# First mixture of experts: the down product with token slots as output rows, and its bias added on VectorE from resident rows

## The diff under test

The down product of the first mixture takes the hidden slots as the stationary operand and the weights as the moving one, so that slots come out as rows: sixteen matmul instructions of 128 columns instead of eight of 256 (each f32 matmul is two instructions in the trace). The two transposes and outT go. The down bias leaves the weights' scratch (its load of 4 byte pieces goes as well); all eight bias rows are loaded once into all partitions, 512 KB, ahead of the first block's loads. VectorE reads the block's expert into a register and adds that expert's row to both halves; ScalarE multiplies by the token's weight.

```diff
-        scratch_0, ... = expert_scratch_0(nc, sem, w1_0, b1_0, w2_0, b2_0)
+        scratch_0, ... = expert_scratch_0(nc, sem, w1_0, b1_0, w2_0)

 expert_scratch_0:
-    width = F0 + F0 + F0 // P + 1
+    width = F0 + F0 + F0 // P
...
-        pool.dma_start(scratch[:, width - 1:width], b2_0.rearrange("e (f a) -> (e f) a", a=1), ...)

 expert_blocks(..., scratch_landed, bias_dram):
-    outT = [sb(f"outT{j}", [P, BS]) for j in range(2)] if not gated else None
+    bias_rows = sb("bias_rows", [P, NEXP * D]) if not gated else None
+    added = [sb(f"added{j}", [P, 2, D]) for j in range(2)] if not gated else None
...
-    p_out = [ps(f"p_out{j}", [P, 2 * BS])[:, 0:BS] for j in range(2)] if not gated else None
-    p_back = [ps(f"p_back{j}", [P, 4, D]) for j in range(2 if gated else 1)]
+    p_back = [ps(f"p_back{j}", [P, 4, D]) for j in range(2)]
-    BACK = 1 if gated else 2
+    DONE = 1 if gated else 2

 SyncE:
-                    sp.wait_ge(outT_ready if not gated else back_made, b - RING + 1)
+                    sp.wait_ge(back_made, b - RING + 1)
...
+        if not gated:
+            sp.dma_start(bias_rows[:], bias_dram...broadcast_to([P, NEXP * D])).then_inc(bias_in, 16)
         over_blocks(sp, steps)

 TensorE, for block b-1 (and, before, the transposes of block b-2):
+                pe.wait_ge(hidden_ready, b if gated else n_up * b)
+                if exists(b - 3): pe.wait_ge(result_ready, 2 * (b - 2)) if gated else pe.wait_ge(added_ready, b - 2)
+                for h in range(2):
                     for c in range(n_down):
-                        pe.wait_ge(hidden_ready, n_up * (b - 1) + c + 1)
-                        made = nc.tensor.matmul(p_out[k], weights[n][:, (n_up + c) * P:(n_up + c + 1) * P], hidden[k][:, c, :],
+                        made = nc.tensor.matmul(p_back[k][:, h, :], hidden[k][:, c, h * P:(h + 1) * P],
+                                                weights[n][:, (n_up + c) * P:(n_up + c + 1) * P],
                                                 start=c == 0, stop=c == n_down - 1)
-                    made.then_inc(out_made, 1)
-            if exists(b - 2) and not gated:
-                pe.wait_ge(outT_ready, b - 1)
-                if exists(b - 3):
-                    pe.wait_ge(result_ready, 2 * (b - 2))
-                for h in range(2):
-                    made = nc.tensor.transpose(p_back[0][:, h, :], outT[j][:, h * P:(h + 1) * P], ident[:])
                 made.then_inc(back_made, 1)

 ScalarE, at the end of step b:
-                    act.wait_ge(out_made, b)
...
-                    nc.scalar.activation(outT[k][:], p_out[k], ACT.Identity, bias=weights[n][:, width - 1:width])
+                    act.wait_ge(added_ready, b - 1)
...
+                for h in range(2):
+                    nc.scalar.activation(result[n % 4][:, h, :], p_back[k][:, h, :] if gated else added[k][:, h, :], ACT.Copy,
+                                         scale=rows[n][:, h, D + 1:D + 2]).then_inc(result_ready, 1)

 VectorE, at the end of step b (padding now of block b-1, before of b-2):
-                    vec.wait_ge(back_made, b - BACK + 1)
...
-                    for h in range(2):
-                        nc.vector.tensor_scalar(result[m][:, h, :], p_back[0][:, h, :],
-                                                rows[n][:, h, D + 1:D + 2], None, ALU.mult).then_inc(result_ready, 1)
+                    whose = vec.value_load(tables["starts"][0:1, bass.ds(b - 1, 1), 1], min_val=0, max_val=(NEXP - 1) * P)
+                    vec.wait_ge(back_made, b)
+                    if exists(b - 3):
+                        vec.wait_ge(result_ready, 2 * (b - 2))
+                    nc.vector.tensor_tensor(added[k][:], p_back[k][:, 0:2, :],
+                                            bias_rows[:, bass.ds(whose, D)].unsqueeze(1).broadcast_to([P, 2, D]), ALU.add)
...
+        if not gated:
+            vec.wait_ge(bias_in, 16)
         over_blocks(vec, steps)

 GpSimd:
-            c = b - BACK
+            c = b - 1
```

More of the change, by code:

```diff
@@ L437, in build @@
         pairs_dram = nc.dram_tensor("pairs_dram", (2 * TOK, D), F32, kind="Internal").ap()
-        scratch_0, scratch_landed, scratch_on_sync, scratch_on_pool = expert_scratch_0(nc, sem, w1_0, b1_0, w2_0, b2_0)
+        scratch_0, scratch_landed, scratch_on_sync, scratch_on_pool = expert_scratch_0(nc, sem, w1_0, b1_0, w2_0)
         with stage_semaphores(nc) as stage_sem, ExitStack() as inner:
@@ L444, in build @@
         with stage_semaphores(nc) as stage_sem, ExitStack() as inner:
-            experts_0(nc, stage_sem, scratch_0, scratch_landed, consts, tables, rows_dram, pairs_dram, x_sb, ident, stats)
+            experts_0(nc, stage_sem, scratch_0, scratch_landed, b2_0, consts, tables, rows_dram, pairs_dram, x_sb, ident, stats)
         with stage_semaphores(nc) as stage_sem, ExitStack() as inner:
@@ L1056, in new_factors, with expert_scratch_0 @@
     return on_vector, on_scalar
-def expert_scratch_0(nc, new_sem, w1_0, b1_0, w2_0, b2_0):
-    width = F0 + F0 + F0 // P + 1
+def expert_scratch_0(nc, new_sem, w1_0, b1_0, w2_0):
+    width = F0 + F0 + F0 // P
     scratch = nc.dram_tensor("m0_weights_dram", (E0 * P, width), F32, kind="Internal").ap()
@@ L1075, in on_pool @@
                            allow_slow_non_contiguous=True).then_inc(biases_loaded, 16)
-        pool.dma_start(scratch[:, width - 1:width], b2_0.rearrange("e (f a) -> (e f) a", a=1),
-                       allow_slow_non_contiguous=True).then_inc(biases_loaded, 16)
     def landed(sp):
         sp.wait_ge(loaded, 16 * (E0 + 1))
-        sp.wait_ge(biases_loaded, 16 * (E0 + 1))
+        sp.wait_ge(biases_loaded, 16 * E0)
     return scratch, landed, on_sync, on_pool
@@ L1430, in _, with expert_blocks @@
         step(nc.vector.tensor_scalar(tables["starts"][:, :, 1], of_block[:], float(P), None, ALU.mult))
-def expert_blocks(nc, stack, new_sem, tag, gated, weights_dram, rows_dram, out_dram, tables, slot_id, ident, scratch_landed):
+def expert_blocks(nc, stack, new_sem, tag, gated, weights_dram, rows_dram, out_dram, tables, slot_id, ident, scratch_landed, bias_dram):
     width = weights_dram.shape[1]
@@ L1474, in expert_blocks @@
     up_made, silu_ready, hidden_ready = sem("up_made"), sem("silu_ready"), sem("hidden_ready")
-    out_made, outT_ready, back_made = sem("out_made"), sem("outT_ready"), sem("back_made")
+    back_made, added_ready, bias_in = sem("back_made"), sem("added_ready"), sem("bias_in")
     targets = [sb(f"targets{i}", [P, 2], I32) for i in range(4)]
@@ L1516, in steps @@
                 sp.dma_start(weights[i][:], weights_dram[bass.ds(whose, P), :]).then_inc(weights_in[i], 16)
+        if not gated:
+            sp.dma_start(bias_rows[:], bias_dram.rearrange("e f -> (e f)").rearrange("(a n) -> a n", a=1).broadcast_to([P, NEXP * D])).then_inc(bias_in, 16)
         over_blocks(sp, steps)
@@ L1550, in steps @@
                 n, k = (i - 1) % RING, 1 - j
-                if gated:
-                    pe.wait_ge(hidden_ready, b)
-                    if exists(b - 3):
+                pe.wait_ge(hidden_ready, b if gated else n_up * b)
+                if exists(b - 3):
+                    if gated:
                         pe.wait_ge(result_ready, 2 * (b - 2))
-                    for h in range(2):
[L1556 to L1563, removed]
+                    else:
+                        pe.wait_ge(added_ready, b - 2)
+                for h in range(2):
                     for c in range(n_down):
-                        pe.wait_ge(hidden_ready, n_up * (b - 1) + c + 1)
-                        made = nc.tensor.matmul(p_out[k], weights[n][:, (n_up + c) * P:(n_up + c + 1) * P], hidden[k][:, c, :],
+                        made = nc.tensor.matmul(p_back[k][:, h, :], hidden[k][:, c, h * P:(h + 1) * P],
+                                                weights[n][:, (n_up + c) * P:(n_up + c + 1) * P],
                                                 start=c == 0, stop=c == n_down - 1)
-                    made.then_inc(out_made, 1)
-            if exists(b - 2) and not gated:
-                pe.wait_ge(outT_ready, b - 1)
-                if exists(b - 3):
-                    pe.wait_ge(result_ready, 2 * (b - 2))
-                for h in range(2):
-                    made = nc.tensor.transpose(p_back[0][:, h, :], outT[j][:, h * P:(h + 1) * P], ident[:])
                 made.then_inc(back_made, 1)
@@ L1599, in steps @@
                         if exists(b - 2) and c == 0:
-                            act.wait_ge(out_made, b - 1)
+                            act.wait_ge(back_made, b - 1)
                         at = (n_up + n_down) * P + c
@@ L1608, in steps @@
                 nc.scalar.copy(xT_hi[j][:], p_x[:, 0:BS]).then_inc(xT_hi_ready, 1)
-            if exists(b - 1):
-                n, k = (i - 1) % RING, 1 - j
+            if exists(b - DONE):
+                n, k = (i - DONE) % RING, (i - DONE) % 2
                 if gated:
```

(40 more changed lines are left out.)

## The computation

```python
gate_probs = softmax(x @ Wg + bg)
_, top_idx = top_k(gate_probs, 2)
selected = gate_probs * expert_mask                # the two chosen, made to sum to 1
h = gelu(einsum('bsf,efh->bseh', x, W1) + b1)
expert_out = einsum('bseh,ehf->bsef', h, W2) + b2
return einsum('bsef,bse->bsf', expert_out, selected)
```

## Where the time went without the edit

| What | Value |
|---|---|
| Time, median of three (range) | 2327.83 us (2324.65 to 2329.01) |
| Profiled execution, its time and its span | 2321.56 us, 2319.8 us |
| First mixture's blocks, first row load to last transpose | 1101.86 to 1366.5 us |
| One block in the middle, from its first up matmul to that of the next block | 1241.57 to 1245.16: 3.59 us |
| TensorE idle ahead of p_up, p_out and p_back matmuls, all 71 blocks | 0.3, 0.0 and 0.8 us |
| ScalarE, mean of one: up_hi, xT_hi, outT | 612, 388, 475 ns |
| ScalarE, the four hidden of a block, which overlap | 1.57 us |
| VectorE, mean of one: up_lo, xT_lo, padding, result (2 per block) | 693, 425, 221, 347 ns |
| GpSimd, mean of one: scatter (2 per block), targets | 982, 199 ns |
| GpSimd, issue gaps ahead of the two scatters of a block | 0.51 and 0.30 us |
| Second mixture: down product straight to slots as rows, result on ScalarE (2 per block, 128x128) | 367 ns each |
| Second mixture: one matmul of the down product by itself, median | 275 ns |

### Its profile

How to read it: one execution, slowest core, us unless ns; L and a number is a source line. 1 busy time by engine, 2 the same in 40 slices (tenths; PEclk the granted TensorE clock), 3 DMA queues, 4 the chain that set the end, 5 groups by cost and what they waited for, 6 DMA issues and landing times. The chain is left out here.

```text
span 2319.8 us, 48142 instructions
## 1 busy us (share of the span) xinstructions
PE 1883.2 (81%) x13823; PEld 1718.4 (74%) x13823; DVE 1481.8 (64%) x3836; ACT 1470.2 (63%) x4394; POOL 1145.8 (49%) x1396
## 2 busy tenths in 40 slices
PE   2699999999999999981999953999999822239990
PEld 2599999999999999970899951777777622239990
DVE  3577778787878787873455544676676555546661
ACT  1588888887888888860777733667666410036760
POOL 2233335454545455456365654334334147758885
PEclk9799999999999999995999976999999855569995
DMA  9999900000000000001766643000000211147767
GB/s 205 158 162 156 155 12 16 5 17 6 14 8 12 11 11 11 11 14 34 233 221 219 211 138 84 1 1 0 0 0 0 70 65 50 50 129 239 238 204 222
DMA packets 197782, 196.90 MB, mean 85 GB/s; under 512 B 17902, under 2 KB 168837, under 8 KB 197456
## 3 DMA queue, kind: packets, MB, share of 16 engines
q1 hardware_dynamic: 163120, 152.23, 27.5%
q0 software_dynamic: 17696, 33.89, 4.6%
q10 hardware_dynamic: 16768, 8.39, 1.6%
HBM read 119.20 MB, written 81.29 MB: 86 GB/s over the span
## 5 line engine op out<-in xcount | busy, mean ns | idle before, releaser
L1021 POOL TENSOR_TENSOR a_probs<-a_exps,a_rsums 128x512 f32<-128x512 f32 x256 | 266.1, 1039 | 403.8 <-DVE a_rsums L919 395.6
L892 ACT ACTIVATE a_exps<-a_p_scores,a_negmax 128x128 f32<-128x128 f32 x1024 | 364.8, 378 | 1.5 <-DVE a_negmax L923 1.5
L777 PE MATMUL a_p_scores<-a_kvT,a_queries 128*128 128x128 f32 x2048 | 271.8, 276 | 0.0
L2060 POOL TENSOR_TENSOR a_key_heads<-a_keys,a_head_mask 128x512 f32<-128x512 f32 x128 | 133.3, 1042 | 250.5 <-PE a_p_scores L1900 234.3
L777 PEld LDWEIGHTS a_p_scores<-a_kvT,a_queries 128*128 128x128 f32 x2048 | 252.8, 193 | 0.0
L928 DVE TENSOR_TENSOR a_probsT_lo<-a_p_probsT,a_probsT_hi 128x512 fp32r<-128x512 f32 x256 | 177.1, 692 | 76.2 <-ACT a_probsT_hi L877 74.6
L892 ACT ACTIVATION_READ_ACCUMULATOR a_exps<-a_p_scores,a_negmax 128x1 f32 x1024 | 220.8, 216 | 0.0
L923 DVE TENSOR_REDUCE a_negmax<-a_p_scores 128x4 f32<-128x512 f32 x256 | 174.6, 682 | 56.1 <-PE a_p_scores L777 50.2
L877 ACT CAST a_probsT_hi<-a_p_probsT 128x512 fp32r<-128x512 f32 x256 | 151.4, 591 | 80.6 <-PE a_p_probsT L786 80.0
L935 DVE TENSOR_TENSOR a_attended_lo<-a_p_attended,a_attended_hi 128x512 fp32r<-128x512 f32 x256 | 177.0, 691 | 4.5 <-ACT a_attended_hi L884 2.2
L860 ACT COPY a_queries<-a_p_queries 128x512 f32<-128x512 f32 x256 | 157.5, 615 | 23.4 <-PE a_p_queries L736 23.4
(11 more groups left out here) (339 smaller groups left out, 5866.9 us busy)
## 6 DMA issues: line engine op xcount, KB each, us to landing
m0x_weights<-m_weights_dram SPq DMA_DIRECT2D x71, 514.5 KB, 3.3
rows_dram<-a_blank SPq DMA_DIRECT2D x64, 520.0 KB, 11.8
m1x_weights<-m_weights_dram SPq DMA_DIRECT2D x71, 384.0 KB, 3.6
m0x_rows<-rows_dram SPq DMA_DIRECT2D x71, 130.0 KB, 2.1
m1x_rows<-rows_dram SPq DMA_DIRECT2D x71, 130.0 KB
m0c_pairs<-pairs_dram SPq DMA_DIRECT2D x32, 256.0 KB, 4.7
m1c_pairs<-pairs_dram SPq DMA_DIRECT2D x32, 256.0 KB, 6.2
ctx_sb<-in_ctx_dram ACTq DMA_DIRECT2D x8, 512.0 KB, 15.7
```

What stands on the lines that cost most here:

```text
L777: last = nc.tensor.matmul(p_scores[u % 2][:, i, :], queries[:, 4 * half + i, b, :, :], kvT[j][:, b, :, :], start=True, stop=True)
L892: last = nc.scalar.activation(exps[u % 2][:, i, :], p_scores[u % 2][:, i, :], ACT.Exp, bias=negmax[u % 2][:, i:i + 1], accum_out=sums[u % ...
L1021: nc.gpsimd.tensor_tensor(probs[us % 2][:], exps[us % 2][:], rsums[us % 2][:].unsqueeze(2).broadcast_to([P, 4, P]), ALU.mult).then_inc(pro ...
```

## Measured

About level: a run takes 0.39% less time than it did.

The changed kernel takes 2316.86 us, the median of 6 runs (2311.97 to 2322.38); the kernel before took 2326.09 us in the same comparison (6 runs, 2323.94 to 2329.01). The ratio is 0.9961 with a 95% interval of 0.9943 to 0.998: faster by 0.39%, or 9.2 us by the medians, with an interval of 4.7 to 13.3 us (0.2% and 0.57% of 2326.09).

The account below looks back on a forecast made before the run. The prediction took TensorE to bound the first mixture's blocks; 0.16 us saved in each of 71 blocks gives 11 us, less 2.5 us for the bias load, about 8.5, taken as 8 us: 2320 us, range 2313 to 2329.

Parts of the forecast that it names:

- TensorE bounds the stage: First mixture's blocks: TensorE sets the pace, idling about a microsecond over all 71 blocks; a block takes 3.59 us.
- The saving: TensorE, each of 71 blocks: only the transposes are saved, 0.16 us a block, 11 us in all.
- its two terms: TensorE's block: sixteen short matmuls nearly even with eight long ones (1.71 against 1.73 us); transposes saved, 0.14 us.
- The load of all bias rows: Start of the stage: bias rows queue ahead of the first loads, on the path, charged 2.5 us once.
- VectorE's register load: VectorE, each block: about 0.85 us as between two SyncE issues, making 2.6 us with the addition.
- the rival: VectorE's register load costs some 2 us: 3.8 us a block, time near 2345 us; slower overall had 0.11.
- ScalarE was put at 3.30 us a block: ScalarE, each block: 0.475 us exchanged for 2 x 0.367 us, 3.30 us by durations, under the 3.44 us period.
- GpSimd was put at about 2.9 us a block: GpSimd, each block: about 2.9 us with its issue gaps, under the new period of 3.44 us.
- The forecast's step: All engines other than TensorE, here GpSimd, stay under the new block period of 3.44 us.
- the 8 us forecast: Whole kernel: 11 - 2.5, about 8.5 us, taken as 8 us; faster by over 0.2% with 0.70.

## Looking back

### Why the prediction was right, though its terms were not

The main cause is that two transposes a block left TensorE, which sets the pace of this stage. With those two alone taken out of the old kernel a block went from 3.59 to 3.38 us; with two put into the new kernel it went from 3.44 back to 3.65 us and the kernel to 1.0011 of its time before. The new form of the product, sixteen short matmuls for eight long ones, takes 0.06 us of these 0.21 us back.

- TensorE bounds the stage, before and after: right. It had no idle time ahead of either product in the new trace.
- The saving was forecast as 0.16 us a block, 11 us in all; it measured 0.15 us, and 10.7 us from the first to the last up product. The sum is right, its two terms are not, and that it came out is luck. The forecast held the sixteen short matmuls for even with the eight long ones (1.71 against 1.73 us) and gave the transposes 0.14 us. In fact the transposes cost 0.21 us, and the short matmuls cost 0.06 us more: 16 x 111.7 ns against 8 x (1.89 - 0.379) / 7 = 215.9 ns, or 1.79 against 1.73 us. The error was in reading a group from its first start to the start of the next group: whichever group stands ahead of the up product looks too short, the new product by 0.08 us, the transposes by 0.07 us and the old product, where it stands there, by 0.19 us. The new product and the transposes had both been read in that place, one for the gain and one against it, so the errors cancelled.
- At a granted clock of 1.00 of full from 1118 to 1350 us, the 2.4 GHz level, an added matmul instruction cost 2 x 111.7 - 215.9 = 7.5 ns, and eight of them 0.06 us a block. The Trainium skill, "TensorE: Matmul & The Clock Gate", section "Wait — 56ns, not 53.3ns?", gives each matmul at the higher clock a fixed cost of about 2.5 ns beside its columns; eight more would make 0.02 us a block, an estimate from that page. The direction agrees, and the measurement decides the size.
- The load of all bias rows ahead of the first block's loads was charged 2.5 us. From the last scatter to the first up product it took 11.8 to 12.4 us in three traces without the load ahead and 12.6 to 13.8 us in three with it, so about 1.2 us by the means; 0.4 us of that is SyncE's, the rest lies in the landing of the first blocks and differs between executions. The charge took the load to be serial with the first weights; but SyncE issued it 4.9 us behind the last scatter, 1.0 us before the old kernel's first row load.
- VectorE's register load was taken at 0.85 us, SyncE's price, which made 2.6 us a block for the engine; the rival, by which VectorE would come to set the pace, took 2 us. With five loads a block one measured about 0.46 us, so VectorE needs about 2.0 us with one load, which is hidden behind the wait for the product.
- ScalarE was put at 3.30 us a block with 367 ns for a result; a result took 422 ns, and still ScalarE had 36.2 / 71 = 0.51 us of idle time a block ahead of hidden.
- GpSimd was put at about 2.9 us a block; in the new trace it needs 3.23 us, as a scatter takes 1118 ns on the mean and not 982 ns: in the changed schedule many scatters begin while VectorE splits weights (up_lo), and those take longer. The forecast's step holds, the engine stays under the 3.44 us, but with 0.2 us to spare and not 0.5 us.
- Not foreseen: the end of the stage is 1.4 us shorter, from the last up product to the last scatter 9.1 us instead of 10.5 us. The chain behind the last product lost a step: one addition on VectorE stands for ScalarE's pass over the product (outT) and the transposes. The transposes' own time on TensorE isn't the reason: the end took 9.1 us with two transposes put back into the new kernel, and 11.1 us with them taken out of the old one. Which of the rest shortened it was not isolated.
- The net of 9.2 us lies near the 8 us forecast because the errors of the block's two terms cancelled. The bias was charged 1.3 us too much and the shorter end, 1.4 us, left out: both made the forecast gain too small, by 2.7 us together, which is less than the interval of the measurement (4.7 to 13.3 us) can tell.

### What to carry to other kernels

Where an engine sets the pace, price a change in its stream by the difference between two whole periods, with and without the thing; a start-to-start reading of one group hid 0.07 to 0.19 us here, wherever the up product followed it. Turning a product so that no transpose is needed pays only by the transposes less what shorter matmuls cost: here 0.21 less 0.06 us a block. A load that is needed for a whole stage is not paid at its full length when it is issued ahead of the first block's loads, but it isn't free there: here it cost about 1.2 us by the means of three traces each, and what issuing it later gives was not measured in the time. And when the pacing engine gets faster, the next one must be looked at again: GpSimd now has 0.2 us left in a block, so, if its scatters stay as long, a further saving on TensorE would soon meet it; no run tried that.

### What was not expected of the hardware

- One more f32 matmul instruction for the same number of columns cost 7.5 ns: 111.7 ns for 128 columns against 215.9 ns for 256.
- A load of one value into a register cost VectorE about 0.46 us (five took 2.30 us on the mean of 71 blocks), where about 0.85 us lay between two of SyncE's issues with one load in between.
- ScalarE scaled 128x128 values in 422 ns in the first mixture, from VectorE's sum in SBUF, the on-chip memory, and in 367 ns in the second, from PSUM, where TensorE leaves its products. The source alone doesn't make the difference: with five register loads a block the same instruction, source as before, took 394 ns on the mean.
- GpSimd's scatter of results took 1.21 to 1.51 us where it began 0.04 to 0.34 us behind the start of VectorE's up_lo (51 of the 142 scatters of the changed kernel), the longer the earlier in it it began, and 0.97 to 0.99 us elsewhere. The trace shows that the two go together; no run isolated it.
- In code that the change leaves alone, executions differ by several microseconds (from the last scatter of results to the end, 947.9 to 956.1 us over six traces), and the changed kernel's six runs spread over 10.4 us, as much as the change gains. What makes these differences was not looked into.
